# Shift, first mix and low half of x read from PSUM by halves; states per head; w's rank product by halves; diagonal by predicated copy

### What is the reference?

```python
xn = layernorm(x)
delta = shift_by_one_token(xn) - xn
xp = tanh((xn + delta * mu0) @ W_x0.T)              # five groups of rank 32
mu_i = xp_i @ W_x2_i.T + x_bias_i                   # i = r, w, k, v, g
r, k, v, g = ((xn + delta * mu_i) @ W_i.T for i in (r, k, v, g))
w = tanh((xn + delta * mu_w) @ W_w1.T) @ W_w2.T + b_w2
# per head: o_t = r_t (S + u k_t v_t);  S = exp(-exp(w_t)) S + k_t v_t
o = groupnorm_per_head(o) * gn_weight + gn_bias
s = (o * silu(g)) @ W_o.T
f = gelu(xn @ (alpha1 * sign(w1)).T + b1) @ (alpha2 * sign(w2)).T + b2
out = x + s * silu(f)
```

### Which lines change?

The transposed x is read from `hid_ps` by halves. ScalarE makes `xnT` and `xh` in halves of 512, and the shift, the first mix and the low part `xl` are made on VectorE with `hid_ps` as a source; `xl` was GpSimd's. The first hidden product now also waits for the first mix. The rank product of w puts its two token halves on the two halves of the PSUM partitions (64 output columns of TensorE each), so the tanh is one pass over 128x256, and the second product is two 32-bit ones of 256 columns against zero-padded weights instead of two 16-bit ones of 512. `attend_states` reads St directly, one product per head, in two rounds with a wait between them, and the block copies to Sx go. The diagonal goes into PT by one predicated copy on VectorE from PSUM instead of a small VectorE copy and a product on GpSimd. The orders of the steps on all engines and of the transfers are changed as well; the diff below leaves those lists, the two zero fills, the semaphores and the waits that follow from them out.

```diff
...
-        ident_q = sb("ident_q", [P, Q], F32)
+        ident_q = sb("ident_q", [P, Q], U8)
...
-            def x_out(n, p, _):
+            def x_out(n, p, _, a):
                 act.wait_ge(xnT_psum, n)
                 wait(act, y_ready, NMU * p)
-                act.activation(xnT[:, :, 1:T + 1], hid_halves, ACT.Copy).then_inc(xnT_ready, 1)
-
-            def x_high(n, p, _):
+                act.activation(xnT[:, a, 1:T + 1], hid_ps[:, a, :], ACT.Copy).then_inc(xnT_ready, 1)
+
+            def x_high(n, p, _, a):
                 act.wait_ge(xnT_psum, n)
                 wait(act, hid_psum, MT * p)
-                act.activation(xh[:, :, :], hid_halves, ACT.Copy).then_inc(xh_ready, 1)
+                act.activation(xh[:, a, :], hid_ps[:, a, :], ACT.Copy).then_inc(xh_ready, 1)
...
             def w_tanh(n, p, _):
                 act.wait_ge(w1_psum, n)
                 wait(act, w2_psum, p)
-                act.activation(wst[:, :], front_ps[:, 0:T], ACT.Tanh).then_inc(wsth_ready, 1)
-                wait(act, wst_ready, p)
-                act.activation(wt[:, :], front_ps[:, 0:T], ACT.Tanh).then_inc(wt_ready, 1)
+                act.activation(wt[:, :], front_ps[:, 0:HT], ACT.Tanh).then_inc(wt_ready, 1)
...
-            def diagonal_in(n, p, _):
-
-                once(pool, masks_ready, n)
-                pool.wait_ge(p0_ready, n)
-                wait(pool, o_psum[1], p)
-                pool.tensor_tensor(PT[:, :, :], ident_q[:, :].unsqueeze(1).to_broadcast([P, CH, Q]),
-                                   p0[:, :].unsqueeze(2).to_broadcast([P, CH, Q]), ALU.mult)\
-                    .then_inc(diag_done, 1)
-
-            def x_low(n, p, _):
-                pool.wait_ge(xnT_ready, n)
-                pool.wait_ge(xh_ready, n)
-                pool.tensor_tensor(xl[:, :, :], xnT[:, :, 1:T + 1], xh[:, :, :], ALU.subtract)\
-                    .then_inc(xl_ready, 1)
...
-            def shift(n, p, _):
-
-                once(dve, zeros_ready, n)
-                dve.wait_ge(xnT_ready, n)
-                dve.tensor_tensor(delta[:, :, :], xnT[:, :, 0:T], xnT[:, :, 1:T + 1], ALU.subtract)\
+            def shift(n, p, _, a):
+
+                taken = held(dve, HB * p + a + 1)
+                dve.wait_ge(zeros_ready, 1)
+                dve.wait_ge(xnT_ready, taken)
+                dve.wait_ge(xh_ready, taken)
+                dve.tensor_tensor(delta[:, a, :], xnT[:, a, 0:T], hid_ps[:, a, :], ALU.subtract)\
                     .then_inc(delta_ready, 1)
 
-            def first_mix(n, p, _):
+            def first_mix(n, p, _, a):
                 once(dve, first_loaded, n, 16 * len(first_loads))
-                dve.wait_ge(delta_ready, n)
-                for a in range(HB):
-                    last = dve.scalar_tensor_tensor(y0[:, a, :], delta[:, a, :], mu0_s[:, a:a + 1],
-                                                    xnT[:, a, 1:T + 1], ALU.mult, ALU.add)
-                last.then_inc(y0_ready, 1)
+                dve.wait_ge(delta_ready, HB * p + a + 1)
+                dve.scalar_tensor_tensor(y0[:, a, :], delta[:, a, :], mu0_s[:, a:a + 1],
+                                         hid_ps[:, a, :], ALU.mult, ALU.add).then_inc(y0_ready, 1)
+
+            def x_low(n, p, _, a):
+                taken = held(dve, HB * p + a + 1)
+                dve.wait_ge(zeros_ready, 1)
+                dve.wait_ge(xnT_ready, taken)
+                dve.wait_ge(xh_ready, taken)
+                dve.tensor_tensor(xl[:, a, :], hid_ps[:, a, :], xh[:, a, :], ALU.subtract)\
+                    .then_inc(xl_ready, 1)
...
-            def split_w(n, p, _):
-
-                dve.wait_ge(wt_ready, n)
-                dve.wait_ge(wsth_ready, n)
-                dve.tensor_tensor(wst[GLR:P, :], wt[GLR:P, :], wst[GLR:P, :], ALU.subtract)\
-                    .then_inc(wst_ready, 1)
...
-            def diagonal_out(n, p, _):
+            def diagonal_put(n, p, _):
+                once(dve, zeros_ready, n)
+                dve.wait_ge(masks_ready, 1)
                 dve.wait_ge(diag_psum, n)
-                wait(dve, diag_done, p)
-                dve.tensor_copy(p0[:, :].rearrange("p (b g) -> p b g", b=2),
-                                back_ps[:, :].rearrange("p (b x) -> p b x", b=2)[:, :, 0:CH // 2]).then_inc(p0_ready, 1)
+                wait(dve, o_psum[1], p)
+                dst = PT[:, :, :].rearrange("p (b g) m -> p b g m", b=2)
+                src = back_ps[:, :].rearrange("p (b x) -> p b x", b=2)[:, :, 0:CH // 2].unsqueeze(3)\
+                    .to_broadcast([P, 2, CH // 2, Q])
+                msk = ident_q[:, :].unsqueeze(1).unsqueeze(1).to_broadcast([P, 2, CH // 2, Q])
+                dve.copy_predicated(dst, msk, src).then_inc(diag_done, 1)
...
-            def spread(n, p, _):
-                once(dve, zeros_ready, n)
-                dve.wait_ge(st_ready, (NQ - 1) * n)
-                wait(dve, o_psum[1], p)
-                for h in range(NH):
-                    q = slice(DK * h, DK * h + DK)
-                    last = dve.tensor_copy(Sx[q, :, h % HP, :], St[q, :, :])
-                last.then_inc(sx_ready, 1)
...
+            def place_ww2(n, p, _):
                 dve.wait_ge(mix_loaded, 16 * len(mix_loads))
-                dve.tensor_copy(ww2_h[:, :], ww2_f[:, :]).then_inc(ww2_high, 1)
-                dve.wait_ge(ww2_high, 1)
-                dve.tensor_tensor(ww2_l[:, :], ww2_f[:, :], ww2_h[:, :], ALU.subtract).then_inc(ww2_ready, 1)
+                dve.wait_ge(zeros_ready, 1)
+                for b in range(2):
+                    last = dve.tensor_copy(ww2_z[b * GLR:(b + 1) * GLR, b, :], ww2_f[b * GLR:(b + 1) * GLR, :])
+                last.then_inc(ww2_ready, 1)
...
             def ffn1(n, p, _, m):
                 if m == 0:
                     once(pe, sign1_done, n)
-                    pe.wait_ge(xh_ready, n)
-                    pe.wait_ge(xl_ready, n)
+                    pe.wait_ge(xl_ready, HB * n)
+                    pe.wait_ge(y0_ready, HB * n)
...
-                project(front_ps[:, 0:T], ww1_s, 0).then_inc(w1_psum, 1)
+                for a in range(HB):
+                    for b in range(2):
+                        last = mm(front_ps[b * GLR:(b + 1) * GLR, 0:HT],
+                                  [(ww1_s[:, a, 0:GLR], yy[:, 0, a * T + b * HT:a * T + (b + 1) * HT])],
+                                  start=a == 0, stop=a == HB - 1)
+                last.then_inc(w1_psum, 1)
 
             def w_proj(n, p, _):
                 once(pe, ww2_ready, n)
                 pe.wait_ge(yt_ready, NMU * p + 3)
-                pe.wait_ge(wst_ready, n)
-                mm(front_ps[:, 0:T], [(ww2_h[:, :], wst[:, :]), (ww2_l[:, :], wst[:, :])])\
-                    .then_inc(w2_psum, 1)
+                pe.wait_ge(wt_ready, n)
+                for b in range(2):
+                    last = mm(front_ps[:, b * HT:(b + 1) * HT], [(ww2_z[:, b, :], wt[:, :])])
+                last.then_inc(w2_psum, 1)
...
             def attend_states(n, p, _):
 
                 done = held(pe, L * n)
+                carried = held(pe, (NQ - 1) * n)
                 pe.wait_ge(wx0_ready, 1)
-                pe.wait_ge(sx_ready, n)
+                pe.wait_ge(st_ready, carried)
                 pe.wait_ge(r_upd, done)
                 begun = [[False, False], [False, False]]
-                for i in range(1, NQ):
-                    c, j = i // 2, i % 2
-                    for hp in range(2):
-                        pair, col = slice(hp * Q, (hp + 1) * Q), hp * BANK + c * P
-                        last = mm(back_ps[j * Q:(j + 1) * Q, col:col + P],
-                                  [(RK[pair, 0, i * Q:(i + 1) * Q],
-                                    Sx[pair, i - 1, :, :].rearrange("p h v -> p (h v)"))],
-                                  start=not begun[hp][j], stop=False)
-                        begun[hp][j] = True
-                last.then_inc(inter_psum, 1)
+                for k in range(HP):
+                    if k:
+                        pe.wait_ge(wx0_ready, 1)
+                        pe.wait_ge(inter_first, n)
+                    for i in range(1, NQ):
+                        c, j = i // 2, i % 2
+                        for hp in range(2):
+                            h = hp * HP + k
+                            head, col = slice(DK * h, DK * h + DK), hp * BANK + c * P + k * DV
+                            last = mm(back_ps[j * Q:(j + 1) * Q, col:col + DV],
+                                      [(RK[head, 0, i * Q:(i + 1) * Q], St[head, i - 1, :])],
+                                      start=not begun[hp][j], stop=False)
+                            begun[hp][j] = True
+                    last.then_inc(inter_psum if k == HP - 1 else inter_first, 1)
...
```

More of the change, by code:

```diff
@@ L623, in first @@
                 do(gelu, ROW2, 1)
+                do(z_tanh, ROW1)
                 do(gelu, ROW2, 2)
                 do(expand, ROW1, 2)
-                do(z_tanh, ROW1)
```

(154 more changed lines are left out.)

367 lines of the change are left out of this document (171 added, 196 removed).

### Where does the old version spend its time?

How to read it: one execution, slowest core, us unless ns; L and a number is a source line. 1 busy time by engine, 2 the same in 40 slices (tenths; PEclk the granted TensorE clock), 3 DMA queues, 4 the chain that set the end, 5 groups by cost and what they waited for, 6 DMA issues and landing times. The chain is left out here.

```text
span 863.3 us, 23466 instructions
## 1 busy us (share of the span) xinstructions
PE 783.5 (91%) x8512; PEld 432.6 (50%) x8512; DVE 704.6 (82%) x1237; ACT 639.8 (74%) x1046; POOL 536.5 (62%) x392
## 2 busy tenths in 40 slices
PE   1889898999999999999999999999999999999755
PEld 1344544546464554646455454646455464645433
DVE  5878878888888988878898888889888888887543
ACT  5688586796868789686868869686887968686441
POOL 1559548385775848477575847657584856756321
PEclk9999999999999999999999999999999999999857
DMA  9200002030200203030020203011020302001100
GB/s 327 79 25 26 2 21 79 2 99 0 85 13 20 77 4 93 0 97 0 24 73 9 88 0 97 0 54 43 14 84 0 97 0 78 19 18 55 47 4 25
DMA packets 41115, 40.60 MB, mean 47 GB/s; under 512 B 6400, under 2 KB 39936, under 8 KB 40576
## 3 DMA queue, kind: packets, MB, share of 16 engines
q1 hardware_dynamic: 40512, 36.05, 13.8%
q10 hardware_dynamic: 576, 4.19, 1.2%
HBM read 23.45 MB, written 8.39 MB: 37 GB/s over the span
## 5 line engine op out<-in xcount | busy, mean ns | idle before, releaser
L722 POOL TENSOR_TENSOR hl<-hf,hh 128x512 f16<-128x512 f32 x128 | 170.9, 1339 | 116.4 <-ACT hf L426 116.3
L443 ACT ACTIVATE Rx<-RK 32x256 f32<-32x256 f32 x384 | 160.7, 418 | 23.8 <-DVE RK L1029 16.1
L733 POOL TENSOR_TENSOR yy<-yt,xnT 128x1024 f32<-128x1024 f32 x80 | 160.3, 2004 | 5.3 <-DVE yt L946 5.3
L946 DVE SCALAR_TENSOR_TENSOR yt<-front_ps,xb_s,delta 128x512 f32<-128x512 f32 x160 | 111.8, 739 | 21.3 <-PE front_ps L1350 21.2
L426 ACT ACTIVATE hh<-hid_ps,b_s,alpha 128x512 f16<-128x512 f32 x128 | 99.3, 776 | 32.3 <-PE ffn_ps L1350 27.9
L763 POOL TENSOR_TENSOR rs<-ss,minus_half 128x8 f32<-128x8 f32 x32 | 56.2, 1772 | 90.0 <-DVE ss L1060 90.0
L1016 DVE COPY_PREDICATED PT<-masks_s,back_ps 128x512 f32<-128x512 uint8 x96 | 87.4, 910 | 28.8 <-PE back_ps L1350 27.4
L1350 PE MATMUL hid_ps<-xh,sign 128*128 128x512 f16 x256 | 97.8, 382 | 9.4 <-POOL xl L756 8.6
L426 ACT ACTIVATE hf<-hid_ps,b_s,alpha 128x512 f32<-128x512 f32 x128 | 99.2, 775 | 0.0
L1350 PE MATMUL ffn_ps<-hh,sign 128*128 128x512 f16 x256 | 98.2, 384 | 0.0
L1350 PE MATMUL ffn_ps<-hl,sign 128*128 128x512 f16 x256 | 97.9, 382 | 0.0
(11 more groups left out here) (122 smaller groups left out, 1567.9 us busy)
## 6 DMA issues: line engine op xcount, KB each, us to landing
xt<-in_x SPq DMA_DIRECT2D x16, 512.0 KB, 4.1
xres<-in_x SPq DMA_DIRECT2D x16, 512.0 KB, 3.8
out_y<-xres SPq DMA_DIRECT2D x16, 512.0 KB, 3.1
xps<-xph SPq DMA_DIRECT2D x128, 32.0 KB, 1.8
xps<-xpl SPq DMA_DIRECT2D x128, 32.0 KB, 1.8
Rx<-in_w_cols ACTq DMA_DIRECT2D x1, 1024.0 KB, 7.1
w_stage<-in_w_rows ACTq DMA_DIRECT2D x1, 1024.0 KB, 9.7
yy<-in_w_cols ACTq DMA_DIRECT2D x1, 1024.0 KB, 11.9
```

The lines of the kernel that those rows point to most:

```text
L443: last = act.activation(dst, src, ACT.Copy)
L722: pool.tensor_tensor(hl[:, m % 2, :], hf[:, m % 2, :], hh[:, m % 2, :], ALU.subtract)\
L733: pool.tensor_tensor(yy[:, o % 2, :].rearrange("p (a t) -> p a t", a=HB), yt[:, o % 2, :].rearrange("p (a t) -> p a t", a=HB), xnT[:, :, 1 ...
L946: last = dve.scalar_tensor_tensor(yt[:, o % 2, a * T:(a + 1) * T], front_ps[:, a * T:(a + 1) * T], xb_s[:, a, k:k + 1], delta[:, a, :], AL ...
```

### How fast was the old version?

| what | value |
|---|---|
| median of 3 runs | 864.72 us (863.89 to 864.85) |
| the profiled execution's own time | 865.13 us |
| its span in the trace | 863.3 us |
| TensorE (PE) busy | 783.5 us, 91% of the span |
| VectorE (DVE) busy | 704.6 us, 82% |
| ScalarE (ACT) busy | 639.8 us, 74% |
| GpSimd (POOL) busy | 536.5 us, 62% |
| mean granted TensorE clock | 0.978 of full speed |

### What happened to the run time?

New time over old: 1.003, so close to no change.

The changed kernel takes 865.83 us (median of 20 runs, 863.61 to 870.15) against 862.97 us before (20 runs, 860.89 to 866.06): a ratio of 1.003 with a 95% interval of 1.0019 to 1.004. It is slower by about 2.9 us.

What follows compares the result with a forecast made beforehand. TensorE was taken to bound the kernel, with waits setting the time at the ends. From 864.7 us, -3 us for the loop, -2 us for the last row and -1 us for the start gave about 859 us, range 848 to 871 us.

Steps and rivals of the forecast that it cites:

- the loop's term: Over the loop's rows: about -0.2 us of work and -0.2 us of idle per row, half expected to survive, -3 us.
- the relief of GpSimd and VectorE is off the path: In the loop: work taken off GpSimd and VectorE was held not to affect the time; no size was given.
- TensorE bounds the loop: In the loop TensorE is busy 96.6 of 100 us, so better order can win only about 1.7 us per row.
- The rank product of w in halves: Per loop row: four products of 64 output columns and 256 tokens replace the 1.95 us product and overlap, -0.95 us.
- The second product: Second w product per row: two 32-bit products of 256 columns, 0.9 us against about 0.43 us, +0.47 us.
- The states per head: `attend_states` per row: 56 smaller records and a drain, about 1.4 against 1.09 us, +0.3 us; the 0.33 us wait before it goes.
- half of 0.4 us per row: Loop row: of about 0.2 us less work and 0.2 us less idle, half was expected to survive.
- The strongest way to the other side: Loop: `hid_ps` held for six VectorE passes, TensorE waiting about 1 us per row, 873 us; slower by over 0.2%: chance 0.25.
- The ends: Start and last row, where waits set the time: about -1 us at the first hidden product, -2 us from block copies.
- The first hidden product: At the start: its 8.56 us wait for the low part of x on GpSimd would shrink, about -1 us.
- The block copies' -2 us: Last row: block copies of 2.48 us alone on the path go, less longer products at low clock, about -2 us.

### Why was the prediction wrong?

The main cause of the measured outcome is the new orders of the steps: under them a loop row of TensorE grew from 49.68 to 50.55 us, some 9 us over the loop, and the start and the last rows gave back only about 7 us. Forecast were 859 us, from a loop 3 us shorter and ends 3 us shorter; measured were 865.8 us against 863.0 us before.

The step that failed is the loop's term, -3 us. It was added up from the sizes of the products; "the relief of GpSimd and VectorE is off the path" stood in place of a price for the added VectorE passes, and the change of the orders was put at nothing without a reason. One by one:

- That TensorE bounds the loop, and that only about 1.7 us of its idle per row could be won, held: the waits shown on TensorE are 1.6 us per row before and after.
- The rank product of w in halves was put at 0.95 us less; it took 1.08 instead of 1.89 us, 0.81 us less. The second product was put at 0.47 us more; it measured 0.43 us more where a 16-bit product follows and 0.63 us more in the changed kernel, where small products follow. The states per head, put at 0.3 us more and a wait of 0.33 us less, took 1.67 us instead of 1.24 us, and that wait did go. Each size was nearly right, but with the orders of before the three products together came to 0.05 us more per row (-0.81 + 0.43 + 0.43), not 0.2 us less.
- That half of 0.4 us per row, 0.2 us of work and 0.2 us of idle time, would be won and survive failed, but by little: with w in halves and the states per head alone, in the orders of the kernel before, the row was 49.68 us, not shorter at all. A wait of 0.41 us for a select (VectorE's copy of a level into the chunk matrix) appeared behind the shorter rank product. That kernel still took 859.92 us against 864.1 us for the kernel before on the same chip.
- "The relief is off the path" left out the load. Two of the four parts add VectorE passes at places where TensorE then waits. With the predicated diagonal added in the old orders (1.3 us on VectorE instead of 0.18 us, ahead of the mixes and selects) the row was 50.89 us and the kernel 875.3 us. With the new path of x (the passes from `hid_ps` on VectorE) added instead, it was 52.12 us and 906.9 us.
- The new orders take these waits away again, and pay for it in TensorE's own sequence. The three kernels in the old orders that had the new products had 47.8 to 48.0 us of a row outside the shown waits; the changed kernel has 48.97 us. That is 1.1 us per row more than with w in halves and the states per head alone in the old orders (47.90 us), some 12 us over the 11 regular rows. It is there whatever part is undone in the new orders: 48.96 us, with a row of 50.53 us, without the path of x, 48.6 us with the states copied as before, 49.5 us with w as before, 49.7 us without the path of x and the predicated diagonal.
- The strongest way to the other side named the hold on `hid_ps` by six VectorE passes, at 1 us per row and 873 us. With the old orders it was real, and larger: 1.9 us per row at the first hidden product. In the changed kernel the passes are spread around the normalisations, and undoing them left row and time unchanged (50.53 us and 865.6 us).
- The ends were put at 3 us less. They gave about 7 us, and not as the forecast had them. The first hidden product started 3.4 us sooner, not 1 us, because the high part of x no longer stands behind the long ScalarE passes. The last two rows and the tail took 5.8 us less in the profiled executions, with TensorE busy 14.3 instead of 9.8 us between 820 and 840 us, at a mean clock of 0.72 instead of 0.50. The block copies' -2 us was right for a kernel in the old orders (with w in halves and the states per head alone the last row got 2.9 us shorter), but in the changed kernel a g product of 5.36 us stands in their place, and the last row got 1.2 us shorter. That the ends gave more than forecast, and so hid most of the loop's loss, was luck.

The 1.1 us can be followed in part, by distances from the start of one product to the next, against the kernel with w and states alone in the old orders. The six levels take 4.13 instead of 3.83 us, the second product of w 1.06 instead of 0.86 us, the output transposes 1.09 instead of 0.87 us, the transposes of x 1.06 instead of 0.87 us, attend, cut in two, 2.16 instead of 2.01 us, and the products of v, g and r 0.1 us more each; some others are a little shorter. Part of this is the change between tile shapes, of which the new orders have 22 per row instead of 19. In the changed kernel the last 16-bit record of 512 columns before attend's second half starts at 402.52 us and the small product at 402.83 us, 0.31 us later, while before the transposes of x, which use the whole array, the distance is 0.22 us (404.57 to 404.79). The Trainium skill, TensorEngine Tiling (Array Packing), Key Properties, says that changing the tiling mode drains TensorE; the trace agrees, with 0.09 us more. A row of the changed kernel goes ten times from the whole array to a part of it, the kernel with w and states alone eight times, so by an estimate from these distances this is about 0.2 of the 1.1 us. Putting attend together again, two changes fewer, shortened the row by 0.12 us. Another part is waits too short to be labelled: the copy of v, which the g product needs, comes behind a square on ScalarE that waits for attend's second half:

```profile
404.28 0.59 ACT L503 ACTIVATE on<-back_ps 128x512 f32<-128x512 f32 x1
404.76 1.03 ACT L486 ACTIVATE vf<-front_ps 128x1024 f32<-128x1024 f32 x1
```

These are ScalarE's lines of the changed kernel in the timeline view. The copy ends at 405.79 us and the g product starts at 405.84 us, 0.2 us later than its place behind the transposes would be. How the 1.1 us divides over all steps was not settled: the orders were not changed one by one beyond attend. Two kernels were not run, all four parts in the old orders and the changed kernel with the diagonal alone undone, so the price of the new orders by themselves is not measured as a time. The runs also don't show that no order could do better. They show that with all four parts and these new orders a row is 0.87 us longer, and that each of the two sets of orders fits its own steps: with the path of x and the diagonal as before, the new orders took 902 us where the old ones took 860 us.

### What carries over to other kernels?

When TensorE is 96% busy and another engine 86%, that engine is not off the path: where its passes stand in the order matters more than how many there are, and a part that frees it on average can hold TensorE up at one point. Price a reordering as a change of its own, by what stands next to what (changes of tile shape, a copy behind a wait), and time each part in the old orders first: here two parts alone gave 859.9 us, and all four 865.8 us. A shorter product pays only if what the next one waits for is ready sooner too.

### What did the runs show of the hardware?

The shift with both inputs in SBUF took 2.48 us for 1024 columns in the loop of the kernel before, while GpSimd ran beside it, and 1.22 us at the start, when GpSimd stood. The timeline of the kernel before, both places:

```profile
12.20 1.22 DVE L903 TENSOR_TENSOR delta<-xnT 128x1024 f32<-128x1024 f32 x1 [3.25 <-ACT xnT L411]
...
457.73 2.07 POOL L756 TENSOR_TENSOR xl<-xnT,xh 128x1024 f16<-128x1024 f32 x1
...
458.40 2.48 DVE L903 TENSOR_TENSOR delta<-xnT 128x1024 f32<-128x1024 f32 x1
```

The slow one begins under GpSimd's 2.07 us pass and ends 1.1 us behind it. In the changed kernel, with one input in PSUM, the two halves took 1.28 us together:

```profile
407.86 1.28 DVE L881 TENSOR_TENSOR delta<-xnT,hid_ps 128x512 f32<-128x512 f32 x2
```

There GpSimd had a pass over SBUF beside it as well (its difference of the hidden halves, 407.48 to 408.64 us). The Trainium skill, SBUF — State Buffer, SBUF: two separate sides, says that a VectorE instruction with two SBUF inputs and a GpSimd one that reads SBUF lock each other out of a shared port pair, for a whole instruction. The trace agrees nearly: had the shift stood until GpSimd's pass ended (459.80 us) and then taken its 1.22 us, it would have ended 0.14 us later than it did. So 1.2 us per row of VectorE's time were won, and yet the row didn't get shorter.

Products of 64 output columns each, in the two column halves of the array, overlapped: eight records of 256 columns took 1.08 us, where sixteen such records of 128 output columns took 3.6 us (the v product), 1.8 us for eight.
